# Attention and dense layer on 8 cores: reordered first stage, causal mask by GpSimd selects on the probabilities

## The chip, the cores and the metric

The kernel runs on the 8 cores of one Trainium2 chip. All cores run the same program on their own inputs, and no data passes between them. The metric is the device time of the slowest core, in microseconds (us). Engines are named as the profile does: PE is TensorE, DVE VectorE, ACT ScalarE, POOL GpSimd, SP SyncE.

## What is computed

A layer norm, a causal attention with 16 heads of 8 columns in fp32, and a dense product with fp8 quantised factors, both added to the input (cut):

```python
xn = layernorm(x)                                  # x: (2, 1024, 128) fp32
Q, K, V = heads(xn @ WQ), heads(xn @ WK), heads(xn @ WV)
score = einsum('bhqd,bhkd->bhqk', Q, K) / sqrt(8) + causal_mask
score = exp(score - max(score)); score /= sum(score)
attn = einsum('bhqk,bhkd->bhqd', score, V).reshape(B, S, E) @ WO
q = lambda a, s: (a / s).astype(float8_e4m3fn)
dense = (q(bf16(xn), s_in) @ q(kernel, s_k)) * (s_in * s_k) + bias
out = x + attn + dense
```

## The kernel before

**Division.** Four cores share one of the two sequences. Core `share` (0 to 3) takes every fourth row as its queries (256, two tiles `QT`), and all 1024 rows as keys (8 tiles, `KT`). Queries are taken in 8 strips of 32, strip s against key tiles 0 to s, and the tile s is the one on the diagonal. There the mask depends on `share`: key p is masked for query r of the strip where p > 4r + share. `core_bits(share)` builds it on the host as a bf16 matrix of 0 and a large negative number.

**First stage.** The inputs come in three chunks (queries, keys 0 to 3, keys 4 to 7). Per tile DVE takes mean and variance, ACT the root, DVE and for two tiles POOL (`POOL_TILES`) normalise (L302). PE turns the tiles (`turn_x`, L666), ACT copies them (`take_xnT`, L447), PE projects (`project`, L674), ACT copies (`take_qk`, L452). fp32 queries and keys are then cut into three bf16 parts: ACT cuts part 0 and part 1 (`cut_part`, L460), POOL forms the remainders (`take_rest`, L403, and `take_low`, L407). DMAs spread the parts over the partitions (`spread_queries`, L311, `spread_keys`, L317), so that one bf16 matmul over 64 rows adds the six part products of a score; most are issued by SP, in order, those of keys(1,1) and keys(2,1) by ACT. The first number is the part, the second the half of the keys. Values are projected by `project_v` (L682), copied by `take_v` (L464) with a column of ones per head (for the sums of the softmax).

**The plan.** Heads go in four groups of four. For each group ten banks "A" (`max_scores`, L735, with mask matmuls L741) compute scores only to find the row maxima: DVE reduces each (L578, L582), through a ring of three PSUM banks. After bank 9 the maxima are joined, and "turn" (L752, L760) writes them into rows of the queries `qz`, so that the next scores come out less their maximum; ACT or DVE copies the result (L509, L326). Then each group has five steps (`STEPS`): scores of one or two key tiles against all later strips (`scores`, L792), then small matmuls with the mask matrix (L798) added into the same banks, an exponential by ACT into `probs` (`exponentiate`, L499), and `values` (L811), the product with the values. After step 4 of a group ACT copies the sum (L492), PE turns it (L770), DVE divides (L634, L637). `plan()` interleaves the banks of group g+1 with the steps of group g, by a table written by hand (`STEP_AFTER`); values run `PV_LAG` steps behind scores, and `probs` has `P_RING` slots. Group 0's banks run ahead of the plan, in fp32 from `qk` directly, with two insertions: after A(0,1) the turning and projection of the second half of the keys, and after A(0,7) both value projections. Steps are numbered 0 to 19 over the groups.

**POOL.** After its parts of the first stage POOL quantises weights and x for the dense product (`quantise`, L373 to L397, 13 instructions each, and a cast L421 between them; a drain stands behind almost every one), then adds the bias (L425).

**The end.** The last sum is copied, turned, divided, turned again (L851), multiplied by WO (L854), added and stored.

Of the kernel before, what the change touches and what calls it, by code (L numbers as in the profile page):

```python
# [66 lines left out]
P_RING = 4  # L67

PV_LAG = 2
# [5 lines left out]
DENSE_AFTER = 30  # L75
# [12 lines left out]
POOL_TILES = [QT + 3, NT - 1]  # L88
# [5 lines left out]
for _name, _width in (("eye", 128), ("heads", J // 2)):  # L94
    CONSTS[_name] = slice(_at, _at + _width)
    _at += _width
# [13 lines left out]
STEPS = [(0,), (7, 1), (6, 2), (5, 3), (4,)]  # L110
NSTEP = len(STEPS)
# [7 lines left out]
def step_pieces(step):  # L119

    pieces, at = [], 0
    for t in STEPS[step]:
        pieces.append((at, t))
        at += 2 * width(t)
    return pieces

def step_width(step):
    return 2 * sum(width(t) for t in STEPS[step])
# [39 lines left out]
def layer_kernel(nc, xk, xq, w_in, wf, s_in, s_k, bias, consts_in, bits_in, out):  # L169
    ctx = ExitStack()  # L170
    with ctx:
# [103 lines left out]
        probs_free = sem("probs_free")  # L275
        out_free = sem("out_free")
# [53 lines left out]
        def _(sp):  # L330
# [15 lines left out]
            spread_queries(sp, 1)  # L346
            spread_keys(sp, 1, 0)
            spread_keys(sp, 0, 1)
            spread_queries(sp, 2)
            spread_keys(sp, 2, 0)  # L350

# [5 lines left out]
        def _(pool):  # L357
# [5 lines left out]
            pool.memset(vr_heads[:, :, :, DK], 1.0).then_inc(vr_set, 1)  # L363
            pool.wait_ge(rstd_ready, 1)
            normalise_tile(pool, POOL_TILES[0]).then_inc(xn_ready_pool, 1)
            pool.wait_ge(rstd_ready, 2)
            normalise_tile(pool, POOL_TILES[1]).then_inc(xn_ready_pool, 1)

            def quantise(src, dst, n):
# [3 lines left out]
                pool.tensor_scalar(f_a[:, 0:w], src, half_inverse[:, n:n + 1], FP8_TOP, ALU.mult, ALU.min)  # L373
                pool.drain()
                pool.tensor_scalar(f_a[:, 0:w], f_a[:, 0:w], -FP8_TOP, None, ALU.max)
                pool.drain()
                pool.tensor_copy(f8_big[:, 0:w], f_a[:, 0:w], saturate=False)
                pool.drain()
                pool.tensor_copy(f_c[:, 0:w], f8_big[:, 0:w])
                pool.drain()  # L380
                pool.tensor_scalar(f_b[:, 0:w], f_c[:, 0:w], -0.5, 0.5, ALU.max, ALU.min)
                pool.drain()
                pool.tensor_tensor(f_c[:, 0:w], f_c[:, 0:w], f_b[:, 0:w], ALU.subtract)
                pool.drain()
                pool.tensor_scalar(f_c[:, 0:w], f_c[:, 0:w], 2.0, None, ALU.mult)
                pool.drain()
                pool.tensor_scalar(f_a[:, 0:w], src, inverse[:, n:n + 1], 1.0, ALU.mult, ALU.min)
                pool.drain()
                pool.tensor_scalar(f_a[:, 0:w], f_a[:, 0:w], -1.0, None, ALU.max)
# [531 lines left out]
```

## Time and profile before

| | |
|---|---|
| median of 3 runs | 67.18 us (66.28 to 67.53) |
| profiled execution, its own time | 66.41 us |
| its span (core 7, the slowest) | 64.8 us |
| spans of the cores | 63.6 to 64.8 us |
| mean granted clock of the cores | 0.968 (core 7) to 0.995 (core 1) |
| busy share PE, DVE, ACT, POOL | 81%, 59%, 50%, 45% |
| DMA, mean over the span | 53 GB/s |

Span is the time from the first to the last instruction of a core. Busy shares are of that span. The page cuts it into 40 slices of 1.62 us and gives a digit, in tenths, for each. The chain of waits is followed back from the last instruction, each time to what released it. A timeline row merges equal instructions in sequence; its second number is the time from the first start to the last end. PE matmuls overlap, so that their busy times are longer than what each adds to the chain. "x" with a number counts instructions; an fp32 matmul counts twice.

### The profile page before, as it was taken

The page shows a single profiled execution, that of the slowest core. Times are in us where ns is not written, and L with a number is a line of the kernel's source. Part 1 is how long each engine was busy: PE and PEld are TensorE (multiplying, and loading weights), DVE is VectorE, ACT ScalarE, POOL GpSimd, SP SyncE. Part 2 cuts the span into 40 slices and gives each one's busy share as a digit, 9 for nine tenths or more (in the row PEclk, how much of TensorE's full clock was granted, in tenths as well). Part 3 has the DMA queues.
Part 4 walks back from the last instruction along what each step waited for, and adds up shares of the span by engine and source line. Part 5 has one row for each costly group of instructions (what it writes and reads, how often), then busy time and mean ns, then how long its engine had stood idle before and what let it go on. Part 6 is the DMA issues. An engine that isn't in the chain of part 4 may idle for free.

```text
span 64.8 us, 2544 instructions; the slowest of 8 cores (63.6 to 64.8 us)
## 1 busy us (share of the span) xinstructions
PE 52.3 (81%) x950; PEld 27.6 (43%) x950; DVE 38.3 (59%) x116; ACT 32.4 (50%) x49; POOL 29.4 (45%) x44
## 2 busy tenths in 40 slices
PE   0999885949899965899787999978979999995430
PEld 0333350332249833248245565515446757552310
DVE  2556978760876168979699298997557720220230
ACT  0171167366301558247623669462638689982300
POOL 4996503929610387876877979860000400000000
PEclk9999999999999999657999999999999999999997
DMA  0698510346573653000000000000000000000002
GB/s 0 153 192 185 149 30 0 90 118 169 138 199 82 173 157 105 10 0 5 0 10 5 0 10 0 0 0 10 0 0 10 0 5 10 0 0 0 10 0 81
DMA packets 4460, 3.41 MB, mean 53 GB/s; under 512 B 992, under 2 KB 4192, under 8 KB 4448
## 3 DMA queue, kind: packets, MB, share of 16 engines
q1 hardware_dynamic: 3440, 2.23, 14.4%
q10 hardware_dynamic: 1008, 1.02, 5.4%
q8 instruction: 8, 0.13, 0.8%
q14 instruction: 4, 0.03, 0.2%
HBM read 1.15 MB, written 0.13 MB: 20 GB/s over the span
## 4 chain that ended last, share of the span: by engine, by line
PE 58%; DVE 16%; issue 11%; DMA 4%; ACT 4%; DVEq 1%; ACTq 0%
PE ps L735 17%; PE ps L811 13%; PE ps L792 9%; DVE half_max L582 5%; DMA xs<-xq 4%; PE ps L674 3%; PE ps L682 3%; PE ps L741 3%; PE ps L666 2%; DVE stats L530 2%; ACT xnT L447 2%; DVE xn L302 2%; PE ps L770 2%; PE ps L752 2%; PE ps L798 1%
## 5 line engine op out<-in xcount | busy, mean ns | idle before, releaser
L582 DVE TENSOR_REDUCE half_max<-ps 128x1 f32<-128x512 f32 (+1 forms) x32 | 19.6, 652 | 6.9 <-PE ps L735 3.7
L499 ACT ACTIVATE probs<-ps 128x1024 f32<-128x1024 f32 (+1 forms) x20 | 18.2, 937 | 7.1 <-PE ps L798 6.9
L811 PE MATMUL ps<-probs,vr 128*32 128x256 f32 (+7 forms) x256 | 11.6, 293 | 0.0
L735 PE MATMUL ps<-kr,qt 64*32 64x512 bf16 (+3 forms) x144 | 9.1, 358 | 2.0 <-DVE half_max L582 1.1
L792 PE MATMUL ps<-qz,kr 64*128 64x256 bf16 (+7 forms) x128 | 8.0, 233 | 0.1
L735 PE MATMUL ps<-qk,q_first 64*32 64x512 f32 (+3 forms) x96 | 6.7, 490 | 1.1 <-ACT qk L452 0.8
L656 PE MATMUL ps<-idle 128*128 128x512 bf16 x14 | 5.4, 564 | 1.6 <-DVE idle L519 1.6
L741 PE MATMUL ps<-bits 64*32 64x128 bf16 x128 | 6.0, 231 | 0.5 <-issue 0.5
L735 PEld LDWEIGHTS ps<-kr,qt 64*32 64x32 bf16 x144 | 3.2, 91 | 6.9 <-issue 6.6
L578 DVE TENSOR_REDUCE half_max<-ps 128x2 f32<-128x256 f32 (+1 forms) x8 | 4.2, 557 | 3.2 <-PE ps L741 3.1
L811 PEld LDWEIGHTS ps<-probs,vr 128*32 128x32 f32 x256 | 4.7, 109 | 1.7 <-issue 0.3
L407 POOL TENSOR_TENSOR parts<-rest,parts 128x512 bf16<-128x512 f32 (+1 forms) x3 | 2.9, 996 | 5.2 <-ACT parts L460 5.2
L792 PEld LDWEIGHTS ps<-qz,kr 64*128 64x128 bf16 x128 | 3.1, 95 | 4.3 <-issue 4.0
L634 DVE RECIPROCAL sums_inverse<-ps 128x8 f32<-128x8 f32 x4 | 0.8, 205 | 6.8 <-PE ps L770 6.7
L798 PE MATMUL ps<-bits 64*128 64x64 bf16 x64 | 4.4, 195 | 0.0
L741 PEld LDWEIGHTS ps<-bits 64*32 64x32 bf16 x128 | 3.5, 98 | 1.7 <-issue 1.6
L735 PEld LDWEIGHTS ps<-qk,q_first 64*32 64x32 f32 x96 | 2.2, 105 | 4.2 <-issue 3.8
L425 POOL TENSOR_TENSOR dense_bias<-dense,bias_sb 128x256 bf16<-128x256 bf16 x1 | 0.7, 669 | 7.3 <-DVE dense L629 7.3
L464 ACT ACTIVATE vr<-ps 128x512 f32<-128x512 f32 x2 | 1.2, 600 | 5.5 <-PE ps L682 4.1
L656 PEld LDWEIGHTS ps<-idle 128*128 128x128 bf16 x14 | 1.8, 134 | 4.7 <-issue 4.5
L674 PE MATMUL ps<-xnT,w_sb 128*128 128x512 f32 (+1 forms) x6 | 2.9, 558 | 1.1 <-ACT xnT L447 1.1
L360 POOL MEMSET kr<- 128x4096 f32 x1 | 3.5, 3512 | 0.4 <-POOLq L858 0.4
(78 smaller groups left out, 74.5 us busy)
## 6 DMA issues: line engine op xcount, KB each, us to landing
kr<-parts SPq DMA_DIRECT2D x9, 128.0 KB, 2.6
qt<-parts SPq DMA_DIRECT2D x6, 64.0 KB, 2.0
kr<-parts ACTq DMA_DIRECT2D x3, 128.0 KB, 2.3
xs<-xk ACTq DMA_DIRECT2D x1, 256.0 KB, 3.1
w_sb<-w_in ACTq DMA_DIRECT2D x2, 128.0 KB, 5.8
xs<-xk SPq DMA_DIRECT2D x1, 256.0 KB, 5.9
xs<-xq SPq DMA_DIRECT2D x1, 128.0 KB, 2.9
out<-y SPq DMA_DIRECT2D x1, 128.0 KB, 2.0
```

Of the source, the lines that this page charges most:

```text
L360: pool.memset(kr[:].rearrange("p n a t -> p (n a t)").bitcast(fp32), BF16_ONES).then_inc(rows_set, 1)
L407: pool.tensor_tensor(parts[:, 2, CUTS[n]], rest[:, CUTS[n]], parts[:, 1, CUTS[n]], ALU.subtract).then_inc(part_ready[2], 1)
L499: act.activation(probs[:, n % P_RING, :].rearrange("p (b c) -> p b c", b=2)[:, :, 0:used], ps_scores[:, n % S_RING, :, 0:used], ACT.Exp, s ...
L578: return dve.tensor_reduce(flat[:, ends[0]:ends[1] + 1:ends[1] - ends[0]], bank[:, 0:2 * 128 * pieces[0][3]].rearrange("p (u k) -> p u k", ...
L582: last = dve.tensor_reduce(flat[:, at:at + 1], bank[:, col:col + 128 * tiles], AX.X, ALU.max, negate=True)
L656: pe.matmul(ps[:, 7, :], idle[:, 0:128], idle[:], start=True, stop=True)
L674: pe.matmul(proj(n), w_sb[:, min(n, 1), :], xnT[:, first * 128:(first + tiles) * 128], start=True, stop=True).then_inc(projected, 1)
L735: last = pe.matmul(bank[STRIP * n:STRIP * (n + 1), col:col + tiles * 128], queries, keys, start=(m == 0), stop=not masked and m == len(pie ...
L741: last = pe.matmul(bank[STRIP * n:STRIP * (n + 1), col:col + 128], strip_eye[rows, 0:STRIP], mask[rows, :], start=False, stop=col == maske ...
L792: pe.matmul(banks[:, h, at:at + width(t)], tile_keys(2 * g + a, t)[rows], qz[rows, 2 * g + a, STRIP * t:SQ], start=(at == 0), stop=False, ...
L798: last = pe.matmul(banks[:, h, col:col + 2 * width(t)].rearrange("p (a q) -> p a q", a=2)[:, :, 0:STRIP], mask[rows, :], strip_eye[rows, 0 ...
L811: last = pe.matmul(ps_out[32 * j:32 * j + 32, STRIP * t:SQ], vr[:, t, VC * (J * g + j):VC * (J * g + j) + VW], probs[:, n % P_RING, at:at ...
```

## The change

**Keys shifted by the host.** Each core's keys are moved by 3 - share rows, with copies of row 0 ahead of them. The diagonal mask is then p > 4r + 3 on all cores. The copies are kept out of the sums by a column `valid` of the constants, which multiplies the first value tile and stands in its ones.

**Mask.** The mask matmuls of the scores (L798) go; those of the max banks stay. POOL sets the masked probabilities to zero after the exponential with `affine_select`, in place in `probs`, one instruction for each key tile of a step, on 4 heads x 32 columns (128 elements a partition), and one for both tiles in the steps (7, 1) (256 elements). That makes 28 instructions. `values(n)` waits for `probs_masked`. A head's columns now begin at multiples of 256 (`PAIR`) in the bank, not packed.

**POOL's order.** `quantise` becomes a generator. Six of its instructions run first, then after the select of each of the steps 0 to 10 two more portions (one portion has two instructions); the bias add follows step 15.

**Plan.** Values lag three steps, `probs` has six slots, the dense product comes later.

**First stage.** Order on ACT, SP, DVE, POOL and PE as in the diff. `spread_queries` of part 1 goes from SP to ACT, keys(2,1) from ACT to SP, the second POOL tile to DVE; project(2) follows A(0,2), the second value projection follows A(0,9).

```diff
...
-P_RING = 4
-
-PV_LAG = 2
+P_RING = 6
+
+PV_LAG = 3
...
-DENSE_AFTER = 30
+DENSE_AFTER = 32
...
-POOL_TILES = [QT + 3, NT - 1]
+POOL_TILES = [QT + 3]
...
-for _name, _width in (("eye", 128), ("heads", J // 2)):
+for _name, _width in (("eye", 128), ("heads", J // 2), ("valid", 1)):
...
+DENSE_STEP = 15
+PAIR = 256
+POOL_OPS = [2, 2, 2, 2, 2, 2, 2, 2, 2, 2, 2, 0, 0, 0, 0, 0, 0, 0, 0, 0]
...
             spread_queries(sp, 0)
             sp.wait_ge(rows_set, 1)
             spread_keys(sp, 0, 0)
-            spread_queries(sp, 1)
             spread_keys(sp, 1, 0)
-            spread_keys(sp, 0, 1)
             spread_queries(sp, 2)
             spread_keys(sp, 2, 0)
+            spread_keys(sp, 0, 1)
+            spread_keys(sp, 2, 1)
...
-            pool.memset(vr_heads[:, :, :, DK], 1.0).then_inc(vr_set, 1)
+            pool.memset(vr_heads[:, 1:, :, DK], 1.0).then_inc(vr_set, 1)
...
-            pool.wait_ge(rstd_ready, 2)
-            normalise_tile(pool, POOL_TILES[1]).then_inc(xn_ready_pool, 1)
-
-            def quantise(src, dst, n):
+            pool.wait_ge(consts_loaded, 16)
+            pool.tensor_copy(vr_heads[:, 0, :, DK], const("valid").broadcast_to([128, H])).then_inc(vr_set, 1)
+
+            def quantise(src, dst, n, done):
...
+            def quantise_both():
+                pool.wait_ge(f_loaded, 64)
+                pool.wait_ge(factors_ready, 3)
+                yield from quantise(wf_sb[:], w_fp8[:], 1, w_quantised)
+                pool.tensor_copy(f_x[:], xnT[:, 0:SQ])
+                yield
+                pool.drain()
+                yield from quantise(f_x[:], x_fp8[:], 0, x_quantised)
+
+            def mask_probs(n):
+                each = probs[:, n % P_RING, :].rearrange("p (n c) -> p n c", n=4)
+                pool.wait_ge(probs_ready, n + 1)
+                if n % NSTEP == 1:
+                    pool.affine_select(out=each[:, :, 0:2 * STRIP], in_=each[:, :, 0:2 * STRIP], pattern=[[0, 4], [0, 2], [SHARE, STRIP]],
+                                       compare_op=ALU.is_ge, fill=0.0, base=SHARE - 1, channel_multiplier=-1).then_inc(probs_masked, 1)
+                    return
+                for col, _ in step_pieces(n % NSTEP):
+                    diagonal = each[:, :, col:col + STRIP]
+                    last = pool.affine_select(out=diagonal, in_=diagonal, pattern=[[0, 4], [SHARE, STRIP]], compare_op=ALU.is_ge,
+                                              fill=0.0, base=SHARE - 1, channel_multiplier=-1)
+                last.then_inc(probs_masked, 1)
...
-            pool.wait_ge(f_loaded, 64)
-            pool.wait_ge(factors_ready, 3)
-            quantise(wf_sb[:], w_fp8[:], 1).then_inc(w_quantised, 1)
-            pool.wait_ge(xnT_ready, 1)
-            pool.tensor_copy(f_x[:], xnT[:, 0:SQ])
-            pool.drain()
-            quantise(f_x[:], x_fp8[:], 0).then_inc(x_quantised, 1)
-            pool.wait_ge(bank_free, FREED[UNIT_AT["dense", 0]])
-            pool.tensor_tensor(dense_bias[:], dense[:], bias_sb[:].unsqueeze(1).broadcast_to([128, QT, D]),
-                               ALU.add).then_inc(bias_added, 1)
+            work = quantise_both()
+            for _ in range(6):
+                next(work)
+            for n in range(NG * NSTEP):
+                mask_probs(n)
+                for _ in range(POOL_OPS[n]):
+                    next(work, None)
+                if n == DENSE_STEP:
+                    pool.wait_ge(bank_free, FREED[UNIT_AT["dense", 0]])
+                    pool.tensor_tensor(dense_bias[:], dense[:], bias_sb[:].unsqueeze(1).broadcast_to([128, QT, D]),
+                                       ALU.add).then_inc(bias_added, 1)
...
-                act.activation(vr_heads[:, n * KT // 2:(n + 1) * KT // 2, :, 0:DK],
-                               ps[:, V_BANKS[n], :].rearrange("p (t h d) -> p t h d", h=H, d=DK), ACT.Copy).then_inc(v_copied, 1)
+                values = ps[:, V_BANKS[n], :].rearrange("p (t h d) -> p t h d", h=H, d=DK)
+                if n == 0:
+                    act.wait_ge(consts_loaded, 16)
+                    act.activation(vr_heads[:, 0, :, 0:DK], values[:, 0], ACT.Copy, scale=const("valid"))
+                    act.activation(vr_heads[:, 1:KT // 2, :, 0:DK], values[:, 1:], ACT.Copy).then_inc(v_copied, 1)
+                else:
+                    act.activation(vr_heads[:, KT // 2:, :, 0:DK], values, ACT.Copy).then_inc(v_copied, 1)
             take_std(0)
             take_xnT(0)
             take_xnT(1)
+            take_std(1)
             take_qk(0)
-            take_std(1)
             cut_part(0, 0)
             take_qk(1)
             cut_part(0, 1)
+            cut_part(1, 0)
+            act.wait_ge(qt_zero, 1)
+            spread_queries(act, 1)
             take_xnT(2)
-            cut_part(1, 0)
             cut_part(1, 1)
             take_qk(2)
             cut_part(0, 2)
-            act.wait_ge(vr_set, 2)
-            take_v(0)
             cut_part(1, 2)
             spread_keys(act, 1, 1)
+            act.wait_ge(vr_set, 3)
+            take_v(0)
             take_v(1)
-            spread_keys(act, 2, 1)
...
-                used = step_width(n % NSTEP)
+                used = pair_width(n % NSTEP)
...
-                act.activation(probs[:, n % P_RING, :].rearrange("p (b c) -> p b c", b=2)[:, :, 0:used],
-                               ps_scores[:, n % S_RING, :, 0:used], ACT.Exp, scale=SCALE).then_inc(probs_ready, 1)
+                act.activation(probs[:, n % P_RING, :].rearrange("p (n c) -> p n c", n=4)[:, :, 0:used],
+                               ps_scores[:, n % S_RING, :, :].rearrange("p b (a c) -> p (b a) c", a=2)[:, :, 0:used], ACT.Exp,
+                               scale=SCALE).then_inc(probs_ready, 1)
...
+            take_rstd(1)
+            normalise(1, LOTS[1][0:2])
             dve.wait_ge(consts_loaded, 16)
             dve.wait_ge(qk_ready, 1)
             for a in range(J // 2):
                 last = dve.tensor_scalar(q_first[:, a, :], qk[:, 0:SQ], const("heads")[:, a:a + 1], None, ALU.mult)
             last.then_inc(q_first_ready, 1)
-            take_rstd(1)
-            normalise(1, LOTS[1])
+            normalise(1, LOTS[1][2:])
...
-                        at = col + width(t) * a
+                        at = PAIR * a + col
...
-                            pe.matmul(banks[:, h, at:at + width(t)], tile_keys(2 * g + a, t)[rows],
-                                      qz[rows, 2 * g + a, STRIP * t:SQ], start=(at == 0), stop=False, skip_group_check=True)
-                for col, t in step_pieces(step):
-                    for h in range(2):
-
-                        rows = slice(HALF * h, HALF * (h + 1))
-                        last = pe.matmul(banks[:, h, col:col + 2 * width(t)].rearrange("p (a q) -> p a q", a=2)[:, :, 0:STRIP],
-                                         mask[rows, :], strip_eye[rows, 0:2 * STRIP], start=False, stop=(t == STEPS[step][-1]),
-                                         skip_group_check=True)
+                            last = pe.matmul(banks[:, h, at:at + width(t)], tile_keys(2 * g + a, t)[rows],
+                                             qz[rows, 2 * g + a, STRIP * t:SQ], start=(at == 0),
+                                             stop=(a == 1 and t == STEPS[step][-1]), skip_group_check=True)
...
-                pe.wait_ge(probs_ready, n + 1)
+                pe.wait_ge(probs_masked, n + 1)
                 for col, t in step_pieces(step):
                     for j in range(J):
-                        at = C * (j % 2) + col + width(t) * (j // 2)
+                        at = C * (j % 2) + PAIR * (j // 2) + col
...
                     if op == ("A", 0, 1):
                         turn_x(2)
+                    if op == ("A", 0, 2):
                         project(2)
                     if op == ("A", 0, SECOND_HALF + 1):
                         project_v(0)
+                    if op == ("A", 0, len(A_BANKS) - 1):
                         project_v(1)
...
+    c[:, CONSTS["valid"]] = p[:, None] >= SHARE - 1 - share
...
-def core_bits(share):
+def core_bits():
...
-    after = p[None, :] > SHARE * r[:, None] + share
+    after = p[None, :] > SHARE * r[:, None] + SHARE - 1
...
-        xk = x[b].reshape(2, KT // 2, 128, D).transpose(0, 2, 1, 3)
+        shift = SHARE - 1 - share
+        xk = np.concatenate([x[b, :1]] * shift + [x[b, :S - shift]]).reshape(2, KT // 2, 128, D).transpose(0, 2, 1, 3)
         xq = x[b, share::SHARE].reshape(QT, 128, D).transpose(1, 0, 2)
         in_maps.append({"xk": np.ascontiguousarray(xk), "xq": np.ascontiguousarray(xq), **weights,
-                        "consts_in": core_constants(share), "bits_in": core_bits(share)})
+                        "consts_in": core_constants(share), "bits_in": core_bits()})
...
```

## Rows read from the trace of the kernel before

**Rows 1.** The page: TensorE's busy line, its busy slices (tenths), its clock slices.
```profile
PE 52.3 (81%) x950; PEld 27.6 (43%) x950; DVE 38.3 (59%) x116; ACT 32.4 (50%) x49; POOL 29.4 (45%) x44
...
PE   0999885949899965899787999978979999995430
...
PEclk9999999999999999657999999999999999999997
```

**Rows 2.** Chain of waits, first stage: start us, us, what.
```profile
11.47 1.32 PE ps L735 x16
12.80 0.60 PE ps L666 x4
...
13.48 0.61 ACT xnT L447
...
14.22 1.10 PE ps L674 x2
...
19.60 1.98 PE ps L682 x16
...
24.82 0.06 DVE max_parts L601
```

**Rows 3.** Timeline, first stage: start us, us, engine, line, operation [idle before, releaser].
```profile
10.70 1.01 DVE L302 TENSOR_SCALAR xn<-xs,moments,rstd 128x128 f32<-128x128 f32 x3
...
11.42 0.63 ACT L460 ACTIVATE parts<-qk 128x512 bf16<-128x512 f32 x1
...
21.05 0.53 SPq L317 DMA_DIRECT2D kr<-parts  x1
...
21.98 1.22 ACTq L317 DMA_DIRECT2D kr<-parts  x2
...
23.53 0.55 PE L735 MATMUL ps<-kr,qt 64*32 64x512 bf16 x8 [0.45 <-DMA kr<-parts]
...
23.95 1.28 ACT L487 ACT_TABLE_LOAD   x1
```

**Rows 4.** Chain of waits, from the values of step 9 on.
```profile
48.31 0.36 PE ps L811 x8
48.67 0.35 PE ps L792 x8
49.02 0.06 PE ps L798 x4
...
57.29 1.45 PE ps L811 x40
```

**Rows 5.** Timeline of PE and ACT: first scores, first and last four exponentials.
```profile
27.66 0.61 PE L792 MATMUL ps<-qz,kr 64*128 64x256 bf16 x4
...
28.42 1.02 ACT L499 ACTIVATE probs<-ps 128x1024 f32<-128x1024 f32 x1 [2.12 <-PE ps L798]
...
54.71 3.42 ACT L499 ACTIVATE probs<-ps 128x1024 f32<-128x1024 f32 x4
```

**Rows 6.** The first exponential in core 1.
```profile
27.92 1.02 ACT L499 ACTIVATE probs<-ps 128x1024 f32<-128x1024 f32 x1 [1.69 <-PE ps L798]
```

**Rows 7.** Timeline of POOL.
```profile
5.40 0.26 POOL L362 MEMSET vr<- 128x184 f32 x1
5.59 0.33 POOL L363 MEMSET vr<- 128x128 f32 x1
...
24.85 0.29 POOL L377 CAST f_big<-f_a 128x128 fp8e4<-128x128 f32 x1
...
27.13 0.54 POOL L385 TENSOR_SCALAR f_c<-f_c 128x128 f32<-128x128 f32 x1 [0.16 <-issue]
...
31.24 0.40 POOL L421 CAST f_x<-xnT 128x256 bf16<-128x256 f32 x1
...
39.93 0.85 POOL L389 TENSOR_SCALAR f_a<-f_a 128x256 f32<-128x256 f32 x1 [0.15 <-issue]
...
42.81 0.72 POOL L397 TENSOR_TENSOR x_fp<-f_c,f_a 128x256 bf16<-128x256 f32 x1
```

More of the change, by code:

```diff
@@ L123, in step_pieces, with pair_width @@
         pieces.append((at, t))
-        at += 2 * width(t)
+        at += width(t)
     return pieces
-def step_width(step):
-    return 2 * sum(width(t) for t in STEPS[step])
+def pair_width(step):
+    return sum(width(t) for t in STEPS[step])
 def plan():
@@ L275, in layer_kernel @@
         probs_free = sem("probs_free")
+        probs_masked = sem("probs_masked")
         out_free = sem("out_free")
@@ L372, in quantise @@
+            pool.tensor_copy(vr_heads[:, 0, :, DK], const("valid").broadcast_to([128, H])).then_inc(vr_set, 1)
+            def quantise(src, dst, n, done):
                 w = src.shape[1]
                 pool.tensor_scalar(f_a[:, 0:w], src, half_inverse[:, n:n + 1], FP8_TOP, ALU.mult, ALU.min)
+                yield
                 pool.drain()
                 pool.tensor_scalar(f_a[:, 0:w], f_a[:, 0:w], -FP8_TOP, None, ALU.max)
+                yield
                 pool.drain()
                 pool.tensor_copy(f8_big[:, 0:w], f_a[:, 0:w], saturate=False)
+                yield
@@ L378, in quantise @@
                 pool.drain()
                 pool.tensor_copy(f_c[:, 0:w], f8_big[:, 0:w])
+                yield
                 pool.drain()
                 pool.tensor_scalar(f_b[:, 0:w], f_c[:, 0:w], -0.5, 0.5, ALU.max, ALU.min)
+                yield
                 pool.drain()
                 pool.tensor_tensor(f_c[:, 0:w], f_c[:, 0:w], f_b[:, 0:w], ALU.subtract)
+                yield
                 pool.drain()
                 pool.tensor_scalar(f_c[:, 0:w], f_c[:, 0:w], 2.0, None, ALU.mult)
-                pool.drain()
@@ L387, in quantise @@
                 pool.tensor_scalar(f_a[:, 0:w], src, inverse[:, n:n + 1], 1.0, ALU.mult, ALU.min)
+                yield
                 pool.drain()
                 pool.tensor_scalar(f_a[:, 0:w], f_a[:, 0:w], -1.0, None, ALU.max)
+                yield
                 pool.drain()
                 pool.tensor_copy(f8_small[:, 0:w], f_a[:, 0:w], saturate=False)
+                yield
                 pool.drain()
                 pool.tensor_tensor(f_c[:, 0:w], f_c[:, 0:w], f8_small[:, 0:w], ALU.add)
+                yield
@@ L394, in quantise @@
                 pool.drain()
                 pool.tensor_scalar(f_a[:, 0:w], f_c[:, 0:w], OVERFLOW, 0.0, ALU.mult, ALU.mult)
+                yield
                 pool.drain()
-                return pool.tensor_tensor(dst, f_c[:, 0:w], f_a[:, 0:w], ALU.add)
+                pool.tensor_tensor(dst, f_c[:, 0:w], f_a[:, 0:w], ALU.add).then_inc(done, 1)
+                yield
+            def quantise_both():
[3 more added lines that the diff above has]
+                pool.tensor_copy(f_x[:], xnT[:, 0:SQ])
+                yield
+                pool.drain()
+                yield from quantise(f_x[:], x_fp8[:], 0, x_quantised)
```

1 line of the change is left out of this document (removed).

## Prediction

> **What bounds the kernel now.** I read the page first. TensorE (PE) is busy 81% of the span, more than any other engine, and its slices of 1.62 us are nearly full from the first stage to the end [rows 1]. Busy time alone does not say which wait ends last, so I followed the chain of waits. Three stretches matter.
>
> The first stage. PE turns the second half of the keys, waits until ACT has copied the turned tiles (from 13.40 to 14.22 us), projects, runs score banks, then projects all values in 1.98 us before the last two banks of group 0; only then can DVE join the maxima, which are ready at 24.88 us [rows 2]. The first bank of group 1 had been waiting for a keys DMA until 23.53 us, whose issue by SP began at 21.05 us [rows 3].
>
> The middle, about 25 to 49 us: PE alternates between max banks (L735, drained by DVE), scores (L792, L798) and values (L811), an order fixed by the plan.
>
> The end. From the values of step 9 at 48.31 us to the last values at 58.74 us the chain lies on PE almost without a gap [rows 4]; ACT's exponentials run nearly back to back beside it and end just ahead of it (the last four take 3.42 us from 54.71 us) [rows 5]. What remains to 64.8 us (raw copy, turn, divide, output product, store) is untouched. So a microsecond given to PE before 48 us comes out at the end, and a microsecond that PE waits there is lost in full.
>
> **First stage.** Bank A(0,2) moves into the wait for the copy. Two such banks took 1.32 us [rows 2], so 0.66 us of the hole of 0.82 us is filled. Against it, ACT now issues two query DMAs ahead of that copy. Two such issues took 1.22 us [rows 3]. ACT's key cut ends at 12.05 us [rows 3]; the cut of 256 columns behind it takes less than its 0.63 us, I take 0.42, so the copy starts at about 13.7 instead of 13.48 us: 0.2 us back. Half of the value projection, 0.99 us, moves behind the last bank of group 0. Sum 0.66 - 0.2 + 0.99 = 1.45; I take 1.35 us, a tenth off for the extra wakings.
>
> Will a transfer hold it? An issue costs 0.53 to 0.6 us of its queue [rows 3]. The two query DMAs leave SP's queue, and the three second-half key DMAs that stood ahead of keys(2,0) now stand behind it. Keys(2,0) becomes the tenth spread issue, before the fifteenth. Its predecessor, keys(1,0), needs ACT's cut(1,1), which ends near 14.9 us (13.7 + 0.61 + 0.63); after it come two issues of keys(1,0), one of queries, one of keys(2,0), to about 17.3 us. From the last issue to the release of PE before was 2.5 us [rows 3], so PE's data is there at about 19.8 us, and PE wants it at 22.8 us. Covered by 3 us. Keys(2,1), moved from ACT to SP's end, follows the last low part: projection done at 15.6 us, then copy, cut, rest, cut, low part in a row, three on ACT of some 0.63 us and two on POOL of some 1.2 us (two inputs, twice the 256 columns that take 0.72 us in [rows 7], so at most 1.45), 19.9 to 20.4 us; landed 3 us later at about 23.4 us, wanted first by A(1,6), behind the first scores, after 26.3 us. The tile taken from POOL costs DVE a fourth normalisation, 0.34 us (1.01 us for three, from 10.70 us, [rows 3]); even on top of the old end that is 12.05 us, ahead of the turning at 12.80 us. Splitting the first value copy and the extra memset on POOL lie under PE work. ACT's table load now follows the later projection: copy of values 22.8 to 23.4 us, load 1.28 us [rows 3], so the first query copy of about 0.6 us is done by 25.5 us; its reader, the first scores, would start at 27.66 - 1.35 = 26.3 us [rows 5]. Covered by 0.8 us; beyond that a late copy costs PE as much as it is late.
>
> **The mask matmuls.** 64 of them go. Their busy time, 4.4 us, is overlapped pipeline; the chain shows 0.06 us for four [rows 4], so 0.03 us for two. Twelve steps have four, eight have two: 12 x 0.06 + 8 x 0.03 = 0.96 us, of which about 0.40 us lies before step 9's values on the chain. This is all that the removal can return.
>
> **The selects on POOL.** Every values(n) now waits for POOL, and POOL works in order: select of step n, then two quantising instructions. Behind values on PE are the next scores and max banks, and behind these DVE and ACT. So I add up POOL's queue. Before, the quantising ran from 23.30 us undisturbed. Its first six instructions now run before the first select (with POOL free near 20 us, done near 24 us: covered by the wait for the first exponential). The rest, from L385 at 27.13 us to the start of the last one at 42.81 us, took 15.68 us, drains included [rows 7]; all of it now stands before the select of step 9, because steps 0 to 8 take eighteen of the nineteen portions left. Steps 0 to 9 also bring 12 selects of 128 elements a partition (price s) and two of 256 (price L, the steps (7,1)). POOL starts when the first exponential ends, 28.42 + 1.02 = 29.44 us before [rows 5], less 1.35, about 28.15 us. The select of step 9 ends at
>
> 28.15 + 15.68 + 12s + 2L = 43.83 + 12s + 2L.
>
> PE wants it at 48.31 - 1.35 - 0.40 + 0.35 (scores of step 11 now come first, 0.35 us, [rows 4]) = 46.9 us. PE must therefore wait as soon as 12s + 2L exceeds 3.1 us.
>
> The trace has no select. Bounds for s from POOL rows: below, the start-to-start distance of two memsets, 0.19 us, and a cast of 128 elements, 0.29 us; above, the tensor_scalar rows with 0.54 us for 128 and 0.85 us for 256 elements [rows 7]. A tensor_tensor of 256 lies between the cast's 0.40 and that: 0.72 us [rows 7]. I take s = 0.40 and L = 0.60, between cast and tensor_scalar, a little below tensor_tensor since a select reads one input. Then 12s + 2L = 6.0 us and step 9's select ends at 49.85 us: PE has lost 2.95 us against its own pace, first at step 7 (same sum up to there, quantising to 39.93 us [rows 7]: 28.15 + 12.80 + 9s + 2L = 45.75 us; wanted after scores 10, four groups of max banks and values ahead of 46.9 us, so about 2 us earlier, 44.9 us), then at step 9.
>
> From the start of values 9 PE needs what it needed before, 58.74 - 48.31 = 10.43 us, less scores 11 with its masks (0.41) and the masks of steps 12 to 19 (about 0.39): 9.63 us. End of the last values: 49.85 + 9.63 = 59.5 us, plus 0.1 us because the last select stands between exponential and values. Against 58.74 us that is +0.85 us.
>
> From this I take off 0.25 us. In the profiled core the granted clock of three slices (25.9 to 30.8 us) was 0.6, 0.5 and 0.7 of full [rows 1], so for much of it the lower of its two levels, 1.2 GHz, behind PE gaps at 23 to 25.8 us; in core 1 the first exponential started at 27.92 us [rows 6] instead of 28.42 us [rows 5]. The moved projection fills part of the gap, so I credit half of that 0.5 us.
>
> Sum: +0.6 us. The profiled execution took 66.41 us (span 64.8 us and 1.6 us around it), so 67.0 us. The median of the runs shown is 67.18 us, 1.2% above that execution; on its scale the forecast is 67.0 x 67.18 / 66.41 = 67.8 us.
>
> Placing a column range per head at 256 instead of packed leaves ACT's element counts as they were (1024 and 512), so I cost it at nothing. The dense product moves past step 11 and the bias add to POOL's step 15: x is quantised about 50.7 us, wanted after values 11 near 53 us. Covered.
>
> **The rivals.**
> A, the forecast: the first stage gives 1.35 us, POOL takes it back as the new bound of the middle. 40%, within 2%.
>
> B, POOL is no bound or hardly one. With the cast rows (s 0.29, L 0.40; 12s + 2L = 4.3 us) the select of step 9 ends at 48.1 us, the values at 57.9 us: -0.85, with the clock -1.1 us, 66.1 us on the median's scale. With s at 0.19 or less PE keeps its own pace: 46.9 + 9.63 + 0.3 = 56.8 us, -1.9, with the clock -2.2 us, 65.0 us. Faster than 2% needs 12s + 2L under about 4.1 us, s below 0.28. For it: POOL's two cheapest kinds of row. Against it: they do no comparison. 30%.
>
> C, the select costs what a two-operation tensor_scalar costs (s 0.54, L 0.85; 12s + 2L = 8.2 us). Step 9's select ends at 52.0 us, and POOL's own remainder (0.9 us of quantising, about 0.7 us for the bias add, a tensor_tensor of 256 elements [rows 7], another 8.2 us of selects) ends at 61.8 us, so the last values at about 62.2 us: +3.4, with the clock +3.2 us, 70.4 us. It ends slower by over 2% from 12s + 2L = 6.8 us, s about 0.47. For it: the comparison needs an index and a choice for each element. Against it: the select reads one input and its constants are immediate. 30%. The trace agrees for the short ones: the cast rows grow by 0.11 us for 128 elements more [rows 7].
>
> D, the first stage doesn't do what it says (keys or copies late). Then 1.35 us comes on top of each, through POOL's later start; it is inside the range's upper part and in the chances of A and C.
>
> **How the numbers follow.** A, B and C have 40, 30 and 30%. About 2% is what a measurement of this kernel can tell from no change. Faster by over 2% is B's 30%, though B's dearer end at 66.1 us lies on the border; within 2% 40%, slower 30%. The range goes from B's floor to short of C's full price, 65.1 to 69.9 us, and leaves out the extremes of both.
>
> **What would show it.** Right: POOL without a gap from the first select to about step 9; PE idle or late before values 7 and 9, released by POOL; maxima of group 0 ready near 23.5 us; the duration of a select read directly. Wrong: selects under 0.28 us, or POOL with idle time between steps 0 and 9 (then PE's pace rules); PE still waiting for a keys DMA at 22.8 us; the exponentials' last four starting before 53 us (B) or after 57 us (C).

## The result and the profile after

The changed kernel takes 67.35 us, the kernel before 66.84 us (medians of 20 runs each). The ratio is 1.0083, 95% interval 1.0055 to 1.0112: slower by 0.8%, clear of noise but within 2%. Forecast was 67.8 on a scale where the kernel before had 67.18, a ratio of 1.009.

In some executions of every kernel here one or more cores run at a lower granted clock and end late (in the profiled one of the changed kernel it is core 6, with 0.931 and 67.9 us against at most 65.5 us in the others), so the ratios are those of the executions without this, and of the changed kernel I read core 0. To set executions side by side I measure from the first statistics on DVE, since the first load lands up to a microsecond earlier or later from core to core. The table has the median over the eight cores, in us after that moment. "Raw copy" is the start of ACT's copy of a group's sum, behind the group's last values. "Maxima" is the end of DVE's last joining operation.

| | first max bank | maxima of group 0 | first exponential | raw copy of group 0 | values of step 9 | raw copy of group 1 | of group 2 | of group 3 |
|---|---|---|---|---|---|---|---|---|
| before | 7.44 | 20.98 | 23.96 | 34.55 | 43.51 | 44.06 | 49.69 | 54.08 |
| changed | 7.93 | 20.48 | 23.40 | 34.47 | 44.40 | 45.10 | 50.52 | 54.75 |

The first stage gains 0.56 us at the first exponential. Between the raw copies of groups 0 and 1 the change loses 1.1 us. It ends 0.67 us late.

The first stage of core 0, rows of the timelines of DVE, POOL and PE (start us, us):

```profile
10.68 0.60 DVE L306 TENSOR_SCALAR xn<-xs,moments,rstd 128x128 f32<-128x128 f32 x2
11.20 1.02 DVE L606 TENSOR_SCALAR q_first<-qk,consts 128x256 f32<-128x256 f32 x2
...
11.22 0.85 POOL L438 TENSOR_TENSOR rest<-qk,parts 128x256 f32<-128x256 f32 x1 [2.91 <-ACT parts L496]
...
12.47 1.32 PE L779 MATMUL ps<-qk,q_first 64*32 64x512 f32 x16 [1.33 <-DVE q_first L606]
...
24.52 0.45 POOL L392 TENSOR_TENSOR f_c<-f_c,f_b 128x128 f32<-128x128 f32 x1
...
24.55 0.47 DVE L645 TENSOR_TENSOR max_parts<-max_rest,max_parts 128x8 bf16<-128x8 f32 x1
```

The first max bank now waits for q_first on DVE, not for the keys' copy, which came last before. q_first stands behind two normalisations, and the pair takes 1.02 us beside POOL's subtraction. It ends at 12.22 us, POOL's subtraction at 12.07; the last join ends at 25.02 us, POOL's instruction beside it at 24.97.

POOL's queue in core 0, from its first select to those of step 12 (the last row):

```profile
29.10 0.32 POOL L432 TENSOR_SCALAR_AFFINE_SELECT probs<-probs 128x128 f32<-128x128 f32 x1 [4.13 <-ACT probs L541]
29.60 0.54 POOL L395 TENSOR_SCALAR f_c<-f_c 128x128 f32<-128x128 f32 x1 [0.17 <-issue]
...
31.48 0.45 POOL L427 TENSOR_SCALAR_AFFINE_SELECT probs<-probs 128x256 f32<-128x256 f32 x1
...
43.38 1.14 POOL L396 TENSOR_SCALAR f_a<-f_x,inverse 128x256 f32<-128x256 bf16 x1
44.48 0.57 POOL L432 TENSOR_SCALAR_AFFINE_SELECT probs<-probs 128x128 f32<-128x128 f32 x2
...
46.57 0.57 POOL L432 TENSOR_SCALAR_AFFINE_SELECT probs<-probs 128x128 f32<-128x128 f32 x2
...
48.47 0.33 POOL L432 TENSOR_SCALAR_AFFINE_SELECT probs<-probs 128x128 f32<-128x128 f32 x1
48.96 0.73 POOL L411 TENSOR_TENSOR x_fp<-f_c,f_a 128x256 bf16<-128x256 f32 x1 [0.16 <-issue]
...
51.09 0.57 POOL L432 TENSOR_SCALAR_AFFINE_SELECT probs<-probs 128x128 f32<-128x128 f32 x2 [0.73 <-ACT probs L541]
```

POOL stood idle for 4.13 us before the first select and then had no wait for an exponential until step 12. The select that [rows 7] lacked takes 0.32 us for 128 elements, 0.57 us for two in a row, 0.45 us for 256. Where [rows 4] had values of step 9 at 48.31 us behind full PE work, PE now waits for POOL (timeline of PE, core 0):

```profile
45.20 0.64 PE L849 MATMUL ps<-probs,vr 128*32 128x64 f32 x16 [0.86 <-POOL probs L432]
...
47.29 0.64 PE L849 MATMUL ps<-probs,vr 128*32 128x96 f32 x16 [0.53 <-POOL probs L432]
...
48.94 0.51 PE L849 MATMUL ps<-probs,vr 128*32 128x128 f32 x8 [1.01 <-POOL probs L432]
...
58.24 0.86 PE L849 MATMUL ps<-probs,vr 128*32 128x96 f32 x24 [0.38 <-POOL probs L432]
```

These are the values of steps 7, 8 and 9, and of step 18: 2.4 us in the middle and 0.38 us in the tail. (The expectation of e1 calls the first two steps 6 and 7; by their widths they are 7 and 8.)

### The profile page after: what moved, and what is told of

Read it like the earlier page. It is cut to its first block, busy times and chain, and to the rows that moved or that the text cites. A ratio compares the mean times of both kernels' runs of the same rounds, so it can differ in the third digit from the quotient of the medians.

```text
span 67.9 us, 2464 instructions; the slowest of 8 cores (64.6 to 67.9 us)
## 1 busy us (share of the span) xinstructions
PE 54.5 (80%) x886; PEld 25.6 (38%) x886; DVE 38.7 (57%) x117; ACT 32.6 (48%) x50; POOL 37.6 (55%) x72
## 3 DMA queue, kind: packets, MB, share of 16 engines
q10 hardware_dynamic: 1152, 1.02, 5.7%
## 4 chain that ended last, share of the span: by engine, by line
PE 42%; DVE 19%; issue 14%; ACT 9%; DMA 6%; POOLq 2%; POOL 2%; DVEq 1%; ACTq 0%
PE ps L779 14%; DVE half_max L626 8%; PE ps L849 7%; ACT probs L541 6%; DMA xs<-xq 6%; PE ps L718 5%; PE ps L836 4%; PE ps L710 4%; DVE half_max L622 3%; DVE stats L573 2%; PE ps L796 2%; PE ps L726 2%; PE ps L785 1%; PE ps L804 1%; PE ps L814 1%
## 5 line engine op out<-in xcount | busy, mean ns | idle before, releaser
L432 POOL TENSOR_SCALAR_AFFINE_SELECT probs<-probs 128x128 f32<-128x128 f32 x24 | 7.3, 320 | 7.8 <-ACT probs L541 7.6
L779 PE MATMUL ps<-qk,q_first 64*32 64x512 f32 (+3 forms) x96 | 8.2, 581 | 1.3 <-ACT qk L488 0.8
L700 PE MATMUL ps<-idle 128*128 128x512 bf16 x14 | 5.9, 615 | 1.6 <-DVE idle L562 1.6
L438 POOL TENSOR_TENSOR rest<-qk,parts 128x512 f32<-128x512 f32 (+1 forms) x3 | 3.2, 1054 | 5.9 <-ACT parts L496 5.9
L718 PE MATMUL ps<-xnT,w_sb 128*128 128x512 f32 (+1 forms) x6 | 3.8, 729 | 0.2 <-ACT xnT L483 0.2
L483 ACT ACTIVATE xnT<-ps 128x512 f32<-128x512 f32 (+1 forms) x3 | 1.6, 526 | 4.6 <-PE ps L710 4.6
```

What stands on the lines that cost most here:

```text
L432: last = pool.affine_select(out=diagonal, in_=diagonal, pattern=[[0, 4], [SHARE, STRIP]], compare_op=ALU.is_ge, fill=0.0, base=SHARE - 1, ...
L438: pool.tensor_tensor(rest[:, CUTS[n]], qk[:, CUTS[n]], parts[:, 0, CUTS[n]], ALU.subtract).then_inc(rest_ready, 1)
L700: pe.matmul(ps[:, 7, :], idle[:, 0:128], idle[:], start=True, stop=True)
L718: pe.matmul(proj(n), w_sb[:, min(n, 1), :], xnT[:, first * 128:(first + tiles) * 128], start=True, stop=True).then_inc(projected, 1)
L779: last = pe.matmul(bank[STRIP * n:STRIP * (n + 1), col:col + tiles * 128], queries, keys, start=(m == 0), stop=not masked and m == len(pie ...
```

## The experiments

Theory P: POOL's queue is the bound from the first exponential to step 9, and its waits reach the end. Rival Q: the pace is set elsewhere, and the waits only show slack. Ratios are to the kernel before, runs on the same chip; times of single points are medians of the eight cores as in the table, and "end" is the last raw copy (54.08 before, 54.75 changed).

**e1_pool_spread.**

```diff
-POOL_OPS = [2, 2, 2, 2, 2, 2, 2, 2, 2, 2, 2, 0, ...]
+POOL_OPS = [1, 1, 1, 1, 1, 1, 1, 1, 1, 1, 1, 1, 1, 0, ...]
-            for _ in range(6):
+            for _ in range(12):
```

> POOL runs twelve portions of quantising ahead of the first select instead of six, and one instead of two after each select; nothing is left out. Theory P (POOL's queue is the bound of the middle): POOL was idle for 4.1 us before the first select, so the six portions fit there; the select of step 9 ends before PE wants it, the waits of values 6, 7 and 9 on POOL (0.86, 0.53, 1.01 us in core 0, 2.4 us in all) go, 67.35 - 2.2 = about 65.2 us, ratio to the kernel before 0.975. Rival Q (the longer lag, the later dense product and the first stage's late q_first set the pace, POOL's waits only show a slack that DVE would have taken anyway): within 0.3 us of the changed kernel, 67.1 us or more.

Measured: 66.1 us, ratio 0.9913 (0.9866 to 0.9959); raw copy of group 1 at 43.40, end 53.45 us. Waits of PE, core 0 (total us, times, longest):

```profile
PE ps L779 <- DVE half_max L626: 1.2, 4, 0.5
...
PE ps L796 <- DVE half_max L626: 0.4, 1, 0.4
PE ps L849 <- POOL probs L432: 0.4, 1, 0.4
```

Same work, another order, 1.3 us less at the end: the middle's waits were on the path, and Q falls. But P had 2.2 us. The only wait on POOL left is the tail's. The values of step 9 do start 2.2 us earlier (42.21 against 44.40), as P had it. But 0.9 us of that is lost again. These values take 1.1 instead of 0.6 us, with a pause in their middle that the profile puts down to no other engine (PE, core 3; three of their eight matmuls are in the first row):

```profile
45.97 0.84 PE L849 MATMUL ps<-probs,vr 128*32 128x96 f32 x19
46.97 0.42 PE L849 MATMUL ps<-probs,vr 128*32 128x128 f32 x5 [0.15 <-issue]
```

From their end to the end of the last values it is 10.05 instead of 9.65 us. PE's waits for DVE's reduces don't explain it (1.6 us in the two rows, 1.5 us in the changed kernel); the cause is open.

**e2_qfirst_first.**

```diff
-            take_rstd(1)
-            normalise(1, LOTS[1][0:2])
             dve.wait_ge(consts_loaded, 16)
...
-            normalise(1, LOTS[1][2:])
+            take_rstd(1)
+            normalise(1, LOTS[1])
```

> The changed kernel with q_first ahead of the second lot's normalisations on DVE again, as before. Theory P with a first stage that lost 0.5 us to the late q_first (1.02 us for the pair beside POOL's take_rest, against 0.62 before): the first max bank starts about 0.5 us earlier, the pair of q_first takes 0.62 us again, the first exponential and with it POOL's queue start up to 0.5 us earlier, 66.9 us. Rival: the normalised tiles then come later and PE waits for them at turn_x(2), or the query DMAs hold the rest: no gain, 67.3 us.

Measured: 66.9 us, ratio 1.0018 (0.9984 to 1.0053); first max bank 7.44, first exponential 23.07, end 54.42 us. The late q_first cost 0.5 us at the first bank and 0.33 us at the end. DVE, core 0:

```profile
10.45 0.61 DVE L604 TENSOR_SCALAR q_first<-qk,consts 128x256 f32<-128x256 f32 x2 [0.77 <-ACT qk L488]
```

**e3_no_selects.** `mask_probs` returns after its wait; values wait for `probs_ready`. The kernel leaves out the mask of the probabilities.

> The changed kernel without the 28 selects: POOL still waits for each exponential and quantises in the same places, and values wait for the exponential alone; the mask of the probabilities is left out. Theory P: the selects of steps 0 to 9 cost POOL 4.1 us and the tail about 0.5 us; without them PE keeps its pace, 2.4 + 0.5 = 2.9 us less, 64.5 us, ratio to before 0.965. Rival Q: the waits move elsewhere, at most 1 us less, 66.4 us or more.

Measured: 66.29 us median of four runs, 64.92 us at the lowest; there is no ratio with an interval. End 52.25 us: 2.5 us less than the changed kernel, of which 1.95 us by the raw copy of group 1 and 0.55 us behind it. P had 2.9 us. The values of step 9 start at 42.10; from their end to the end of the last values it is 9.1 us, against 9.65 us in the changed kernel.

**e4_first_stage_alone.** The kernel before with the hunks of the diff for SP, the second POOL tile, ACT's order, DVE's order and the places of project(2) and project_v(1).

> The kernel before with only the new order of the first stage on ACT, SP, DVE, POOL and PE; masks, lag and POOL's quantising as before. From the changed kernel's trace the first exponential came 0.55 us earlier after the first load's landing: 66.84 - 0.5 = 66.3 us, ratio 0.992. My forecast's step gave 1.35 us for this part: 65.5 us, ratio 0.98. If the first stage gives nothing: 66.8 us.

Measured: 66.39 us, ratio 0.9941 (0.9899 to 0.9983), first exponential 23.45, values of step 9 43.18, end 53.75 us: 0.33 us gained. My step's 1.35 us is refuted.

**e5_before_no_mask_mm.** The loop over L798 removed from the kernel before, `stop` set on the last score matmul. This kernel too leaves out the mask of the probabilities.

> The kernel before without the 64 mask matmuls of the scores, and nothing in their place: the probabilities are not masked. It prices what the removal can return. My forecast's step: 0.96 us on the chain, so 66.8 - 0.9 = 65.9 us, ratio 0.986. Rival: in the middle DVE's reduces and at the end ACT's exponentials, back to back from step 16, end last beside PE, so that less than half comes out: 66.4 us or more.

Measured: 65.74 us, ratio 0.978 (0.970 to 0.986), end 52.67 us: 1.41 us, more than the 0.96 us forecast. Nearly all of it, 1.2 us, comes before the values of step 9 (42.29 against 43.51), between the raw copies of groups 0 and 1. DVE's join of maxima there, in the kernel before (core 0):

```profile
40.38 0.42 DVE L592 TENSOR_TENSOR max_parts<-half_max 128x8 bf16<-128x8 f32 x1
...
41.37 0.41 DVE L597 TENSOR_TENSOR max_parts<-neg_max,max_parts 128x8 bf16<-128x8 f32 x1
```

and without the mask matmuls (core 0):

```profile
40.60 0.19 DVE L592 TENSOR_TENSOR max_parts<-half_max 128x8 bf16<-128x8 f32 x1
...
41.36 0.19 DVE L597 TENSOR_TENSOR max_parts<-neg_max,max_parts 128x8 bf16<-128x8 f32 x1
```

The same small operations took 0.45 us longer before. In both kernels POOL quantises at that time; moved by a few tenths against its instructions they take 0.19 us, in seven of the eight cores. This would account for the surplus over 0.96 us; it was read, not tested by itself. DVE's stretch ahead of the "turn" is on PE's path there, since the turn waits for it.

**e6_selects_twice.** Every select of steps 0 to 4 doubled:

```diff
                     diagonal = each[:, :, col:col + STRIP]
+                    if n < NSTEP:
+                        pool.affine_select(out=diagonal, in_=diagonal, ...)
+                        pool.drain()
```

> The changed kernel with every select of the steps 0 to 4 done twice, a drain between (a second select on the same elements changes nothing): six extra of 128 elements at about 0.32 + 0.15 us and one of 256 at 0.45 + 0.15 us, 3.4 us more in POOL's queue. Theory P: the queue is full from the first select to step 9, so all of it reaches the end: 67.35 + 3.4 = 70.8 us, ratio to before 1.06. Rival Q (POOL's waits hide behind a slack of some 2 us): 69 us or less.

Measured: 71.38 us, ratio 1.058 (1.046 to 1.070), end 58.13 us, 3.38 us more than the changed kernel. That looks like P's 3.4 us, but the agreement is chance. POOL in core 0, the first select, its double, and the instruction behind the select of step 9:

```profile
28.62 0.32 POOL L438 TENSOR_SCALAR_AFFINE_SELECT probs<-probs 128x128 f32<-128x128 f32 x1 [4.13 <-ACT probs L550]
29.07 0.31 POOL L441 TENSOR_SCALAR_AFFINE_SELECT probs<-probs 128x128 f32<-128x128 f32 x1
...
51.28 0.72 POOL L411 TENSOR_TENSOR x_fp<-f_c,f_a 128x256 bf16<-128x256 f32 x1 [0.16 <-issue]
```

From the first to the last of them it is 22.66 us, against 19.86 us in the changed kernel (29.10 to 48.96 us): the queue grew by 2.8 us. The values of step 9 start 2.76 us later (47.16), in all eight cores alike. So up to step 9 the queue has no slack, and what is put in comes out. Behind step 9 the cores differ. In cores 0, 1, 5 and 7 the last raw copy is 2.6 to 2.8 us late, in cores 2, 3, 4 and 6 4.0 to 4.6 us, and there the granted clock was at its lower level until 55.7 to 57.3 us, after PE's waits for POOL (core 2, 48 to 56 us: 0.57); in the first four cores it was back at 52.6 us at the latest, and values of step 9 start near 51 us. Clock slices of cores 1 and 2:

```profile
PEclk9999999999999999999999995599999999999955
...
PEclk9999999999999999999999999999555699999855
```

The median of 3.38 us therefore holds some 0.6 us of clock.

**e7_mask_alone.** The changed kernel with the old first stage, the counterpart of e4.

> The changed kernel with the old order of the first stage on all engines; shifted keys, selects, POOL's order, lag and ring as changed. Theory P: POOL's queue starts with the first exponential, which comes 0.55 us later than in the changed kernel, so 67.35 + 0.5 = 67.9 us, ratio to before 1.014: the two parts add. Rival Q: the mask part alone costs nothing, and the first stage's late q_first is what makes the changed kernel slower: 66.8 us.

Measured: 69.42 us median of four runs, 68.08 us at the lowest, ratio 1.020 (1.007 to 1.034), end 55.34 us: 1.26 us over the kernel before. With e4's -0.33 that makes +0.93 us, both together measured +0.67 us. So the parts add to within 0.3 us, and the slowdown is the mask part's. PE's waits on POOL are 2.8 us here too (core 0: total, times, longest):

```profile
PE ps L849 <- POOL probs L434: 2.8, 4, 1.0
```

**e8_spread_qfirst_tail.** e1 and e2 together, and two steps masked on PE again:

```diff
+BY_MATMUL = (18, 19)
...
+                if n in BY_MATMUL:
+                    for col, t in step_pieces(step):
+                        for h in range(2):
+                            rows = slice(HALF * h, HALF * (h + 1))
+                            last = pe.matmul(banks[:, h, :]...[:, :, col:col + STRIP],
+                                             mask[rows, :], strip_eye[rows, 0:2 * STRIP], start=False, ...)
-                pe.wait_ge(probs_masked, n + 1)
+                pe.wait_ge(probs_ready if n in BY_MATMUL else probs_masked, n + 1)
```

> The changed kernel with three edits: POOL's quantising spread (twelve portions first, then one per step), q_first ahead on DVE, and steps 18 and 19 masked by matmuls on PE again instead of selects. Theory P: 66.1 (spread) - 0.45 (q_first) - 0.4 (PE's wait of 0.38 us for the select of step 18 goes) = 65.25 us, ratio to before 0.977. Rival: the tail is set by ACT's exponentials, the wait moves there: 65.65 us, 0.983.

Measured: 65.7 us, ratio 0.978 (0.971 to 0.986), end 52.66 us. It beats both kernels. The last values run in one piece (PE, core 0), where the changed kernel had the wait of 0.38 us:

```profile
54.52 1.74 PE L857 MATMUL ps<-probs,vr 128*32 128x32 f32 x56
```

**e9_rest_later.**

```diff
-            take_rest(0)
             take_rest(1)
+            take_rest(0)
...
-                    act.wait_ge(rest_ready, n + 1)
+                    act.wait_ge(rest_ready, max(n + 1, 2))
```

> The changed kernel with POOL's take_rest(0) behind take_rest(1), and ACT's cut of part 1 of the queries waiting for both: POOL computes nothing while DVE makes q_first, whose place on DVE is the changed one. It asks why q_first took 1.02 us in the changed kernel against 0.62 before. If DVE and POOL hold each other up at the SBUF: q_first takes 0.62 us again, the first max bank starts 7.5 us after the first statistics instead of 7.93. If the place behind the normalisations makes it long: 1.02 us and 7.93 us as before. The time of the whole says little, since the query DMAs of part 1 come later.

Measured: first max bank 7.52 us. DVE and POOL, core 0:

```profile
11.31 0.61 DVE L606 TENSOR_SCALAR q_first<-qk,consts 128x256 f32<-128x256 f32 x2
...
13.01 0.98 DVE L614 TENSOR_SCALAR half_inverse<-inverse 128x2 f32<-128x2 f32 x1 [0.51 <-DVE inverse L612]
...
12.82 1.79 POOL L438 TENSOR_TENSOR rest<-qk,parts 128x512 f32<-128x512 f32 x2 [4.39 <-ACT parts L496]
```

In the same place on DVE, without POOL beside it, q_first takes 0.61 us. The holding up has moved on to the next victim, an operation on two elements that takes 0.98 us beside the subtraction (0.57 us in the changed kernel). So the 0.4 us was contention, not the place. The whole took 69.52 us in the one run made; the edit also makes the query parts later, and the first exponential comes at 25.67 us.

**e10_spread_qfirst.** e8 without the matmul masks.

> The changed kernel with POOL's quantising spread and q_first ahead on DVE, all steps masked by selects. Theory P with a tail of its own: 0.4 us slower than the version with steps 18 and 19 masked by matmuls (last raw copy 52.66 us after the first statistics there), so 53.05 us, ratio to before 0.984. Rival (the matmul masks of the tail gave nothing, the gain of that version came from the other two edits): 52.7 us, 0.978.

Measured: 65.71 us, ratio 0.981 (0.976 to 0.987), end 52.96 us. The matmul masks of the last two steps give 0.3 us in the profiles, but the two ratios' intervals overlap, so that the runs' times alone don't show it.

**e11_lag_two.**

```diff
-P_RING = 6
-PV_LAG = 3
+P_RING = 4
+PV_LAG = 2
```

> The changed kernel with values two steps behind scores and four slots of probabilities, as before the change. Theory P: POOL's queue until the select of step 9 is the same, 44.4 us after the first statistics; but scores 11 now stand behind the values of step 9 (0.35 us), and earlier values wait for POOL sooner, which delays exponentials too; last raw copy 0.4 to 1.0 us later than in the changed kernel (54.75), ratio to before 1.014 to 1.023. Rival: the lag hides nothing, same time, 1.008.

Measured: 68.31 us, ratio 1.020 (1.010 to 1.029), end 56.07 us, 1.3 us later than with a lag of three, where P had 0.4 to 1.0 us. Only 0.2 us of it is there at the values of step 9 (44.57 against 44.40), so most of what the third step of lag hides is lost in the steps behind, where POOL has no backlog and the select stands between each exponential and its values. Part of the 1.3 us is clock: in six cores the granted clock was at its lower level for a stretch between 46 and 51 us, around step 9; in cores 4 and 7 it was not, and their last raw copies are 0.75 and 0.9 us later than the changed kernel's. The run changes lag and slots together.

## Why the prediction came out, point by point

**The mechanism held.** POOL's queue became the bound, first felt at step 7 and last at step 9, and gave the first stage's gain back: e1 (order of the same work), e3 (less work) and e6 (more work, passed on in full up to step 9) show it. But the total of +0.9% was met because several terms were off in opposite directions. That is luck, and the terms show how much of it. In us, change against the kernel before, forecast from the rows of core 7 and measured as medians of the cores:

| | forecast | measured |
|---|---|---|
| start of POOL's queue (end of the first exponential) | -1.3 | -0.56 |
| from there to the values of step 9 | +2.8 (21.7 against 18.9) | +1.45 (19.98 against 18.53) |
| from there to the end of the last values | -0.7 (9.73 against 10.43) | -0.21 (10.25 against 10.46) |
| clock | -0.25 | no term |
| sum | about +0.6 | +0.67 |

**First stage, "I take 1.35 us": missed.** It gave 0.50 us at the maxima, 0.56 at the first exponential and 0.33 us at the end (e4). The step that failed is one I didn't cost: DVE's two normalisations ahead of q_first. I counted them only against the turning of the second half, not against the first max bank, for which q_first was then last. It cost 0.49 us at that bank, and 0.4 us of it is DVE held up by POOL (e2, e9). With q_first ahead the maxima come 0.83 us earlier than before, and the first exponential 0.9 us. Another part goes at DVE: the last operation of the join takes 0.47 us (row L645 above), against 0.20 us before, beside a POOL instruction.

**Transfers "covered": right.** PE never waits for a keys DMA in core 0; the gap before group 1's first bank of [rows 3] is gone.

**Price of the select: too high.** s was 0.32 instead of 0.40 us, a second in a row only 0.26 us, L 0.45 instead of 0.60 us. The select of step 9 ended 48.80 - 28.96 = 19.84 us after the first exponential; less the 15.68 us of quantising, that is 4.16 us for 12s + 2L, where I had 6.0. This is the largest miss, 1.84 us. Against it, values started 0.15 us behind the select's end, which I had at nothing, and the stretch that I compared with was 18.9 us in core 7 but 18.5 us in the median core.

**PE's own pace: the sum right, by luck.** I had values 9 wanted 1.4 us earlier than before (1.35 for the first stage, 0.40 for mask matmuls, less 0.35 for scores 11). Freed from POOL they start 1.3 us earlier (e1, 42.21 against 43.51) or 1.4 us (e3, 42.10). But the first stage alone gives 0.33 us there (e4) and the mask matmuls 1.22 us (e5).

**Mask matmuls, 0.96 us: too small, and in the wrong place.** They gave 1.41 us (e5), 1.22 us of it before the values of step 9, where I had 0.40 (by my own count per step it should have been 0.51). I counted the chain's pieces and not that a shift of DVE against POOL changes what DVE's small operations cost. In the changed kernel this surplus is not seen, as PE waits for POOL there.

**From values 9 to the end, "9.63 us plus 0.1": too short by 0.5 us.** It was 10.25 us. The selects behind step 9 cost 0.55 us (e3), where I had 0.1: the exponential of step 18 ends, two selects follow, and PE waits 0.38 us for them. The rest of the term holds: from the end of values 9 on e3, without selects and masks, needs 9.1 us, and my sum says 9.2 (9.63 less 0.42 for these values).

**The clock credit of 0.25 us: wrong as a gain of the change.** The profile that nearly all my rows are from is core 7's, with its low clock at 25.9 to 30.8 us. It was 0.42 us behind the median of the cores at the first exponential (24.38 against 23.96) and 0.70 us at the last raw copy (54.78 against 54.08). That is a matter of which core is read, and no other core before had such a stretch there. In the changed kernel's profile one core, core 6, had a low clock from 10 to 17 us (0.55), in the first stage, and ended 2.1 us behind the median of the cores; no run shows that the moved projection prevents such stretches.

By whole parts the measured terms are -0.33 us (first stage, e4) and +1.26 us (mask part, e7), and the latter is about -1.41 us for the removal (e5) and 2.5 us for the selects (e3, taken in the changed kernel). 0.3 us between the parts' sum and the +0.67 us, and 0.2 us within the mask part, stay open.

**The rivals.** B's price was right and its time was not: 12s + 2L came out at 4.2 us, B's cast rows gave 4.3 and 66.1 us. At the measured price my sum would have said 65.9 us; the measured ratio on the same scale is 67.7 us. What brings the two together is the first stage (0.7 us short), the tail (0.5 us), the clock credit, core 7's longer stretch (0.3 us) and the way from select to values. B's other half, that POOL would have slack, is refuted by e1 and e6. C (70.4 us) fell with the price: from 128 to 256 elements the select grows by 0.13 us, the cast by 0.11, the tensor_scalar by 0.31 us. The Trainium skill's rule on longer bodies (GPSIMD Engine Reference, section 3.1), as I had applied it to the select, is not what the trace shows.

## What to carry to other kernels

Before work is hung on an in-order engine, write down its queue with everything that already stands in it, and compare the end of that queue with the moment at which the next engine wants each item. What was free filler on POOL (15.7 us of quantising) became path as soon as something that PE waits for stood behind it; putting more of it into the idle 4.1 us ahead gave 1.3 us back without removing an instruction. Read the baseline from more than one core: the slowest one may carry a stretch of low clock that the change has nothing to do with, 0.7 us here, as much as the whole effect. For a moved operation ask who reads every operation that it is moved ahead of, not only who reads it.

## What the runs showed of the hardware

Some DVE operations on SBUF take longer while POOL works on SBUF. Two fp32 tensor_scalar of 128x256 took 0.61 us alone and 1.02 us beside POOL's tensor_tensor; one of two elements took 0.98 us beside it (e9); joins of 8 elements took 0.42 instead of 0.19 us (e5). In the two cases of the changed kernel shown above the DVE operation ended 0.15 and 0.05 us behind POOL's instruction, as if it had waited for it. Not every operation beside a busy POOL is held: in the kernel of e5 the same joins took 0.19 us while POOL quantised. DVE's reduces of 128x512 from PSUM kept 0.68 us (0.67 to 0.70) in every kernel from before to e11. The Trainium skill, GPSIMD Engine Reference, section 1, names the SBUF interface as shared, with contention where DVE is in a two-port mode or has two SBUF inputs; the trace agrees for the joins, which have two SBUF inputs, and its size here is 0.2 us and more an operation, by how the moments fall. No row shows the mode of the tensor_scalar.

`affine_select` on POOL, in place in SBUF in fp32, took 0.32 us for 128 elements a partition, 0.26 us more for a second one right behind it, and 0.45 us for 256. A second one with a drain between started 0.45 us behind the first (e6).
